# Squares of the last expert stage shared between ScalarE and GpSimd, and one group of down products put later

**Profile.** One profiled execution on the slowest core, in us unless ns is written; L12 is line 12 of the kernel. 1 busy time (PEld: TensorE's weight loads), 2 busy tenths in 40 slices (PEclk: granted clock), 3 DMA queues, 4 the chain that ended last, 5 costly groups with the idle time before them and its releaser, 6 DMA issues. The chain is left out here.

```text
span 304.9 us, 4564 instructions; the slowest of 8 cores (298.4 to 304.9 us)
## 1 busy us (share of the span) xinstructions
PE 287.4 (94%) x1459; PEld 121.8 (40%) x1462; DVE 227.3 (75%) x541; ACT 237.9 (78%) x314; POOL 127.9 (42%) x124
## 2 busy tenths in 40 slices
PE   7899999999899999999997999999999999979995
PEld 2344222223222222423232333323453899554565
DVE  4874777786886777888976788987469676968844
ACT  2884799999999999999999899998478402533950
POOL 0047578789676685434343435434244200030000
PEclk9965799999999999999999999999999999999999
DMA  5887425744485511311302203200000000000001
GB/s 124 187 237 177 72 66 170 172 147 95 93 238 101 45 21 14 37 16 18 38 10 25 33 4 35 33 5 0 2 0 0 2 1 0 2 0 0 2 2 34
DMA packets 15824, 17.22 MB, mean 56 GB/s; under 512 B 2308, under 2 KB 12312, under 8 KB 15800
## 3 DMA queue, kind: packets, MB, share of 16 engines
q1 hardware_dynamic: 15800, 16.93, 27.2%
HBM read 8.67 MB, written 4.06 MB: 42 GB/s over the span
## 5 line engine op out<-in xcount | busy, mean ns | idle before, releaser
L566 POOL TENSOR_TENSOR r_m<-r_m,r_l 128x512 f32<-128x512 f32 x64 | 82.0, 1281 | 74.9 <-ACT r_l L498 74.9
L498 ACT ACTIVATE r_l<-r_l 128x1536 f32<-128x1536 f32 (+2 forms) x65 | 96.4, 1485 | 0.0
L420 PE MATMUL ps_g<-r_m,kv 128*64 128x512 f32 x256 | 69.9, 623 | 6.5 <-DVE gq L532 4.8
L483 ACT ACTIVATE r_l<-ps_l 128x1024 f32<-128x1024 f32 x64 | 66.5, 1039 | 2.2 <-PE ps_l L385 2.2
L522 DVE TENSOR_TENSOR r_m<-r_l,ps_first 128x512 f32<-128x512 f32 x64 | 43.9, 686 | 30.6 <-ACT r_l L498 30.5
L420 PE MATMUL ps_g<-r_l,kv 128*64 128x512 f32 x256 | 66.0, 592 | 0.0
L508 DVE COPY r_m<-ps_second 128x512 f32<-128x512 f32 x64 | 43.8, 684 | 7.3 <-PE ps_second L385 7.2
L516 DVE TENSOR_TENSOR r_l<-r_m,ps_first 128x512 f32<-128x512 f32 x64 | 43.9, 686 | 1.9
L489 ACT ACTIVATE r_l<-r_l 128x512 f32<-128x512 f32 x64 | 41.6, 650 | 3.9 <-DVE r_l L516 3.6
L420 PEld LDWEIGHTS ps_g<-r_l,kv 128*64 128x64 f32 x256 | 18.6, 138 | 37.1 <-issue 29.2
L1585 PE MATMUL b_ps_u<-f_xnT,up 128*128 128x512 f32 x60 | 29.8, 608 | 0.2
(11 more groups left out here) (224 smaller groups left out, 324.8 us busy)
## 6 DMA issues: line engine op xcount, KB each, us to landing
rq_rep<-rqT SPq DMA_DIRECT2D x16, 256.0 KB, 4.4
qk_scr<-parts SPq DMA_DIRECT2D x2, 672.0 KB, 4.9
qk_st<-qk_scr SPq DMA_DIRECT2D x3, 384.0 KB, 6.9
qk_st<-qk_scr SPq DMA_DIRECT2D x2, 512.0 KB, 5.3
qk_st<-qk_scr SPq DMA_DIRECT2D x6, 128.0 KB, 2.8
qk_st<-qk_scr SPq DMA_DIRECT2D x3, 256.0 KB, 5.5
qk_scr<-parts SPq DMA_DIRECT2D x2, 384.0 KB, 2.9
qk_scr<-parts SPq DMA_DIRECT2D x2, 336.0 KB, 3.9
```

What stands on the lines that cost most here:

```text
L420: last = self.nc.tensor.matmul(self.ps_g[a * KV:(a + 1) * KV, :], self.kv[:, hp, a, j, :], r[:, a, :], start=j == 0, stop=j == SEQ_TILES - 1)
L483: self.nc.scalar.activation(self.r_l[:, (k + 1) % L_SLOTS, L_HEADS], self.ps_l[:], ACT.Ln).then_inc(self.l_logs, 1)
L498: self.nc.scalar.activation(r, r, ACT.Exp, scale=-1.0).then_inc(self.inverted, 1)
L566: self.nc.gpsimd.tensor_tensor(r, r, self.product[:, k % L_SLOTS, :], ALU.mult).then_inc(self.first_inverted, 1)
```

**Old kernel.**

| what | value |
|---|---|
| time, median of 2 runs | 304.98 us (304.28 to 305.67) |
| profiled execution: its time, its span | 306.71 us, 304.9 us |
| spans of its eight cores | 298.4 to 304.9 us |
| mean granted TensorE clock of core 6 (304.9 us) and core 0 (298.4 us) | 0.971, 1.000 |
| busy, slowest core: PE, ACT, DVE, POOL | 94%, 78%, 75%, 42% |
| GpSimd squares (L1548), stages 0 and 1 | x10, 1043 ns each |

**Reference program.**

```python
def relu2(x):
    return jnp.square(jax.nn.relu(x))

x2 = hidden_states.reshape(-1, D)          # layer-normed x
topk_idx, topk_w = _router(x2, gate_w, bias_e)      # 4 of 16 experts, from 2 of 4 groups
combine = jnp.zeros((T, N_EXPERTS)).at[rows, topk_idx].add(topk_w)
def body(acc, inp):
    wu, wd, cw = inp
    y = relu2(x2 @ wu.T) @ wd.T
    return (acc + cw[:, None] * y, None)
routed, _ = jax.lax.scan(body, jnp.zeros_like(x2), (up_w, down_w, combine.T))
shared = relu2(x2 @ shared_up.T) @ shared_down.T
out = routed + shared                      # x = x + out
```

**Patch.** In stage 2 the chunks 1, 3, 5 and 7 in order of work are now squared by GpSimd; ScalarE still squares the other six. On TensorE the down products of the first shared chunk come behind up product 3 rather than 4, and those of the second shared chunk (which is chunk 1, squared by GpSimd) behind the first two spread weights, rather than behind up product 6. GpSimd works on its squares after the two additions of the attention in its program.

```diff
-LAST_FREE, LAST_WEIGHTS_COPY = (4, 6), 8
+LAST_FREE, LAST_WEIGHTS_COPY = 3, 8
...
     def by_pool(n, i):
-        return n < BLOCKS and i % 2 == 0
+        return i % 2 == 0 if n < BLOCKS else i in (1, 3, 5, 7)
...
             nc.gpsimd.tensor_tensor(x[:, 0:BT, :], x[:, 0:BT, :], bc(rows[:, 2, :], 1, [P, BT, D]),
                                     ALU.add).then_inc(beta_added, 1)
+            for i in range(CHUNKS):
+                f.square(pool, 2, i)
...
             for i in range(CHUNKS):
                 if i == LAST_WEIGHTS_COPY:
                     f.turn_weights(pe, 2)
                 f.into_u(pe, 2, i)
-                if i in LAST_FREE:
-                    f.into_y(pe, 2, LAST_FREE.index(i))
+                if i == LAST_FREE:
+                    f.into_y(pe, 2, 0)
             for c in range(W_LAG):
                 f.weights_on_rows(pe, 2, c)
+
+            f.into_y(pe, 2, 1)
             for c in range(ROUTED - LAST_CHUNKS):
                 f.into_y(pe, 2, f.FREE + c)
                 if c + W_LAG < ROUTED:
                     f.weights_on_rows(pe, 2, c + W_LAG)
```

**Forecast.** The last expert stage was taken as bound by the routing chain, then by TensorE's own products. Longer routing +2.9, sooner turn -0.3 and moved down products +0.3 gave about +2.9 us: 307.8 us, range 305.2 to 309.6.

**After the run.** Change in run time: +2.0%.

The changed kernel takes 312.23 us (median of 11 runs, 309.05 to 330.96) beside 306.33 us for the kernel before (median of 10 runs, 302.11 to 345.94). Ratio 1.0204, 95% interval 1.0148 to 1.0260: slower by 4.5 to 7.9 us, and whether by more than 2% stays open. The medians count every execution; the ratios in this document leave out those in a slower state that either kernel has, in which the cores of one die (four of the eight) show a lower granted clock.

The account below looks back on a forecast made before the run.

Parts of the forecast that it names:

- ScalarE's freed time: Last expert stage: four squares fewer on ScalarE let the turn of the weights start at most 0.3 us earlier.
- each square would cost the routing 0.6 to 0.9 us: Last stage's routing on VectorE: four GpSimd squares of 1.04 us each delay it, 2.4 to 3.4 us in all.
- the sum would end at +2.9 us: Whole kernel: 2.9 for the routing, less 0.3, plus 0.3, giving about +2.9 us.
- the longer routing: Last expert stage: routing steps held under GpSimd's squares delay the turn of the weights and all that follows, +2.9 us.
- a sooner turn of the weights: TensorE, last stage: the turn, 0.3 us behind the last routing step, can start at most 0.3 us earlier.
- the moved down products: Second shared chunk's 1.05 us on TensorE replaces a 0.56 us wait; later down products start 0.3 to 0.5 us later.
- a risk upward: TensorE idles 3 us ahead of the turn of the weights and its clock falls behind it; no size given.
- The way to the other side: Routing: if only one square meets a step that stops, the turn comes forward and the kernel ends at about 304.5 us.

**Why the prediction was partly right, and where it failed.**

**The main cause of the measured outcome.** GpSimd's four squares hold up the routing, which sets when the last routed chunks can begin; the routing grows by 3.13 us. Ahead of the turn of the weights TensorE stands still for 3.48 us, and seven of eight cores then work for a while at half clock, which costs another 1.5 to 2.7 us. With all of the change kept but the squares made to wait for the end of the routing, the stage fell from 25.9 us to 21.06 us, and the time to 1.0017 of the kernel before (0.9971 to 1.0063), against 1.0204 for the change.

**That ScalarE's freed time would be worth little: right, though the small gain has another source.** ScalarE paced the up products at one chunk in 1.15 us, but the turn of the weights waited for the routing, only 0.3 us away. With the new order of TensorE alone, all squares on ScalarE, the turn comes 0.29 us sooner and the second shared chunk costs 0.10 us where 0.3 had been put down: the stage is 0.18 us shorter than before. It is just as short, 21.06 us, when GpSimd makes the four squares behind the routing, so the 0.29 us come from the new order and the freed time of ScalarE was worth nothing that the traces show.

**That each square would cost the routing 0.6 to 0.9 us and all four would meet it: right.** The held steps took 0.99, 0.89, 1.11 and 0.95 us; alone they take 0.22, 0.17, 0.23 and 0.17. The excess is 0.77 + 0.72 + 0.88 + 0.78 = 3.15 us, and the routing went from 7.78 to 10.92 us. The forecast had been read from two steps of an earlier stage, 0.94 and 0.82 us under a square. (It counted 31 steps in the routing; the trace has 35 instructions from 32 lines. Nothing in the sum hangs on that.) That this is GpSimd occupying something, and not who computes the squares, was shown by four multiplications added to the kernel before whose results nobody reads: the routing took 2.57 us more and the time 1.0101 of before (1.0056 to 1.0145). The Trainium skill, SBUF — State Buffer, section "SBUF: two separate sides", says that GpSimd and VectorE share one pair of SBUF ports as an exclusive lock, held for the whole instruction, against VectorE operations with two SBUF inputs or in a two-port mode. This case's traces agree with such a lock: held steps end 0.02 to 0.08 us behind the square, while a reduction, the maxima and the products with a PSUM operand keep their usual time under it. Two of the four held steps (0.89 and 0.95 us) have one tensor as input; in which mode they ran no trace here shows.

**That the sum would end at +2.9 us: the step that failed.** The sum was +2.9 for the longer routing, -0.3 for a sooner turn of the weights and +0.3 for the moved down products. Measured were +3.13, -0.29 and +0.10, together +2.94 us; on the one core of the changed kernel that kept its clock the stage grew by just that (24.19 against 21.24 us). What was wrong is that the sum ended there, with the lost clock at nothing. The prediction itself foresaw some 3 us of idle TensorE and named the fall of its clock as a risk upward, at no price. It happened on seven of eight cores: from the turn to the third spread weight 5.7 to 7.0 us instead of 4.15 to 4.25. With matmuls of no use in the idle stretch, and the routing as late as ever, all eight cores took 4.25 us there, and the stage was 24.2 us in both executions with a profile. The missing term is therefore +1.5 to +2.7 us, half to nine tenths of the one that was priced, and since the time is that of the slowest core, one core without the loss is no help.

The times of the slowest core show this less sharply: with the idle stretch filled the kernel gave 0.9996 of before (0.9914 to 1.0079) and, run again, 1.0054 (0.9999 to 1.0109), beside 1.0161 (1.0080 to 1.0241) for the changed kernel measured with it. The fastest core of each execution, which lost least of its clock elsewhere, shows it plainly: 298.4 us before, 301.5 us with the stretch filled, 303.2 us with the change (medians of 17, 13 and 7 executions). That is 3.1 us for the late routing and 1.7 us for the clock, and the slower cores of the changed kernel lose up to 2.7.

The Trainium skill, TensorE: Matmul & The Clock Gate, section "HAM oscillation — how this bites in real kernels", describes this: a wait that leaves the engine idle long enough brings the gate down, and the next stretch of work starts cold. The trace agrees on one core and in part on another. On core 5 the granted clock fell within the 3.48 us of nothing, and the work began at 0.50; on core 0 it was still 1.00 for the first 0.9 us of new work, then 0.50 for about 3 us, then back. A third, core 4, idled as long and kept 1.00.

**That the time would be 307.8 us, at most 309.6: too low.** The measured 312.2 us are 4.4 us more. Of these, 1.5 to 2.7 us are the clock's term. Another 1.3 us are the base: the kernel before, run more often, had a median of 306.3 us and not 305.0. What is left, 0.4 to 1.6 us, no run assigns; it lies within the interval of the difference, 4.5 to 7.9 us. That interval reaches to both sides of 2%, and the forecast gave 0.93 to a change within 2%.

**The way to the other side, one held step only: it did not happen.** Its mechanism is real: a reduction that began 0.19 us after a square took its usual 0.25 us, and two products with a PSUM operand took 1.29 us under squares and 1.28 without. But they are few in the routing, and a passing step is followed by one that does not: in the changed kernel all four squares found theirs.

**What to carry to other kernels.**

Before an idle GpSimd is given work, look at what VectorE does in that stretch: a chain of small dependent SBUF steps pays nearly the whole length of each GpSimd instruction, here 0.7 to 0.9 us for a square of 1.04 us, while operations with a PSUM operand pay nothing. If the work can wait until such a chain is over, a single wait can make it free, as it did here. And when a forecast leaves TensorE idle for some microseconds ahead of a dense stretch, put the lost clock into the sum on the slowest core, not into the risks.

**What was not expected of the hardware.**

Equal cores, running the same program with the same idle stretch, did not agree on the clock: with 3.48 us of idle TensorE one of eight cores kept it in one execution and none in another, and the loss ranged from 1.4 to 2.7 us. With 2.11 us of idle, in the kernel before with GpSimd's added multiplications, three of eight lost it. With 0.35 us (the order alone, or the squares late) or 0.46 us (the stretch filled) none did. The loss is larger where the clock falls within the idle stretch (2.5 us on core 5 of the changed kernel) than where it falls in the work behind it (1.7 us on core 0). Why cores differ stays open.
